# A state-space layer on eight cores: the projection for C in plain fp32 instead of three products of rounded parts

## The chip, the cores and the metric

The kernel runs on the eight cores of one Trainium2 chip. Every core computes its own 128 tokens of the output and the three 128-token blocks before them in its sequence (zeros where there are none), with no exchange between cores. The metric is device microseconds from start to end of the slowest core. A core has TensorE (matmuls, PE), VectorE (DVE), ScalarE (ACT), GpSimd (POOL), and SyncE (SP), which here only issues DMAs.

## The reference

What has to be computed, cut to what matters here (two sequences of 512 tokens, model width 512, 128 heads of 64 channels, 8 groups of 16 heads, state 128):

```
h = x * rsqrt(mean(x*x)) * norm_w
proj = h @ in_proj_w.T                   # gate 8192 | hidden 8192 | B 8x128 | C 8x128 | dt 128
hid, B, C = silu(causal_conv4(proj[hidden, B, C]))
dt = softplus(dt + dt_bias);  A = -exp(A_log) * dt
y = (C_i . B_j * exp(sum A)) applied to hid*dt   # within the block and across blocks
y = group_norm((y + Dp*hid) * silu(gate)) * gnorm_w
x = layernorm(x + x + y @ out_proj_w.T);  x = layernorm(x + x @ kernel + lora(x) + bias)
```

All inputs are fp32. C is needed only for the core's own 128 tokens, plus 4 tokens of history for the convolution: 132 columns. All other projections of a conv tile run over 512 columns.

## The kernel before

**Matmuls of rounded parts.** Operands of the large matmuls are split into two fp32r parts: high (`hTh`, `wch`, ...) is the value rounded by a copy into fp32r, low (`hTl`, `wcl`, ...) is what is left. `split3` (L366 to L370) adds three products into a PSUM bank: weights high by inputs high (L368), weights high by inputs low (L369), weights low by inputs high (L370). In the rows, for projections, these are `bank<-hTh,wch`, `bank<-hTl,wch` and `bank<-hTh,wcl`. The contraction over 512 takes four steps k, so one projection is twelve matmuls.

**Conv tiles.** There are 81 weight tiles of 128 output channels: tile 0 is dt, then ten per group: B, C, and eight of hidden channels. Tile m of group g is at place t = (m-1) mod 10; t = 0 is B, t = 1 is C. Each tile's weights (256 KB) pass through: SP loads them into one of four buffers `rawc` (L273); ACT copies them into the high part `wch` (`split_tile`, L671); POOL subtracts to get the low part `wcl` (`tile_lo`, L1168); PE projects (`project`). `wch` and `wcl` have three slots. Then ACT takes the first tap of the convolution out of the bank (L706), DVE adds three more (L896), ACT applies silu (L721). Hidden tiles are turned by PE against the identity (L422), and DVE scales them into `hd` (L913).

**Order.** Every engine's order is written out by hand: a loop over g and t, in which each engine does its share of tile n (PE is one to two tiles ahead), and the remaining work of group g-1, by slots: the product within the own block (L468, `within`), the product with the past (L454, `from_past`), C times B (L413, `turn_b`), the gate's turning (L489, `turn_gate`), and `project_out` of the groups before. ACT and POOL split three tiles ahead. SP issues loads six tiles ahead, and waits on `wc_lo` (tiles whose low part is done) before it overwrites a `rawc` buffer. All waits are semaphore counts: `proj` counts projected tiles, `taps` finished convolutions.

**Start.** PE keeps busy with matmuls on zeros (L580) while x arrives and is normed; ACT makes `hTh` (L799), DVE `hTl` (L1036). Projections 0 (dt), 1 (B) and 2 (C of group 0) follow, then a LoRA product (L548). From dt, ACT (L803 to L806) and DVE (a polynomial of ten steps, L1042 and L1049, then scans) make the decays. In ACT's order the split of tile 2 stands ahead of L803.

The change touches the SP loads, `project`, `split_tile`, `tile_lo`, and POOL's start.

Of the kernel before, what the change touches and what calls it, by code (L numbers as in the profile page):

```python
# [24 lines left out]
F32 = mybir.dt.float32  # L25
F32R = mybir.dt.float32r
ALU = mybir.AluOpType
ACT = mybir.ActivationFunctionType

P = 128  # L30
# [6 lines left out]
OWN = PRE * P  # L37
KD = D // P
GC = HPG * HD
CT = GC // P  # L40
NT = CT + 2
# [9 lines left out]
HIST = TAPS  # L51
NRAW, NW = 4, 3
# [3 lines left out]
NTILES = NG * NT  # L56
# [17 lines left out]
def build(nc, x, live, lora_gate, norm_w, w_tiles, w_gate, conv_tab, dt_bias, a_log, w_out,  # L74
          ffn_w, ffn_b, lora_a, lora_b, lora_as, lora_bs, ident, causal, rank_sel, cs_scr, ecs_scr, out):
    with ExitStack() as ctx:
        def sb(name, shape, dt=F32):
            return ctx.enter_context(nc.sbuf_tensor(name, shape, dt))

        def sem(name):  # L80
            return ctx.enter_context(nc.semaphore(name))
# [32 lines left out]
        hTh = sb("hTh", [P, KD, SEQ], F32R)  # L114
        hTl = sb("hTl", [P, KD, SEQ], F32R)
        rawc = sb("rawc", [P, NRAW, KD * P])
        wch = sb("wch", [P, NW, KD, P], F32R)
        wcl = sb("wcl", [P, NW, KD, P], F32R)
        rawg = sb("rawg", [P, 2, GC])
        wgh = sb("wgh", [P, KD, GC], F32R)  # L120
        wgl = sb("wgl", [P, KD, GC], F32R)
# [39 lines left out]
        s_nh, s_ssx, s_px, s_rx, s_xn, s_xT, s_hTh, s_hTl = (  # L161
            sem(n) for n in "s_nh s_ssx s_px s_rx s_xn s_xT s_hTh s_hTl".split())
# [5 lines left out]
            sem(n) for n in "s_la s_lb s_kern s_lsh s_sel s_ab s_abc s_weff s_weffs".split())  # L168

        ld_c = [sem(f"ld_c{i}") for i in range(NRAW)]  # L170
        ld_g = [sem(f"ld_g{i}") for i in range(2)]
        ld_o = [sem(f"ld_o{i}") for i in range(2)]
        ld_dec, ld_ecs = sem("ld_dec"), sem("ld_ecs")
# [3 lines left out]
        wc_hi, wc_lo, wg_hi, wg_lo, wo_hi, wo_lo = (  # L177
            sem(n) for n in "wc_hi wc_lo wg_hi wg_lo wo_hi wo_lo".split())

        proj, tap3, tap2, tap1, taps, silu, turn, hev, btk = (  # L180
            sem(n) for n in "proj tap3 tap2 tap1 taps silu turn hev btk".split())
# [14 lines left out]
        def need(engine, signal, count):  # L196

            if count > 0:
                engine.wait_ge(signal, count)
# [38 lines left out]
        def out_weights(w, wc, wg, q):  # L238


            if q == NG * NPAIR - 2:
                return wc[:, 0:2].rearrange("p s k n -> p (s k n)")
            if q == NG * NPAIR - 1:
                return wg[:, 0, :]
            return w[:, q % 2, :]

        def out_bank(g):
            return bank[1] if g == LAST else bank[5]

# [4 lines left out]
        def proj_bank(m):  # L254

            g, t = divmod(m - 1, NT)
            if m > 0 and t > NT - 3:
                return bank[6 + t - (NT - 2)]
            return bank[m % 2]
# [7 lines left out]
        def _(sp):  # L267
            def load_tile(m):

                if m > NTILES:  # L270
                    return
                need(sp, wc_lo, m - NRAW + 1)
                sp.dma_start(rawc[:, m % NRAW, :], w_tiles[m]).then_inc(ld_c[m % NRAW], 16)  # L273

            def load_gate(q):
                if q >= NG * KD:
# [88 lines left out]
        def _(pe):  # L365
            def split3(out_, wh, wl, xh, xl, first, last):  # L366

                nc.tensor.matmul(out_, wh, xh, start=first, stop=False)  # L368
                nc.tensor.matmul(out_, wh, xl, start=False, stop=False)  # L369
                return nc.tensor.matmul(out_, wl, xh, start=False, stop=last)  # L370

            def project(m):

                g, t = divmod(m - 1, NT)
                cols = slice(OWN - HIST, SEQ) if m > 0 and t == 1 else slice(0, SEQ)
                pe.wait_ge(wc_lo, m + 1)
                if m == 2:
                    pe.wait_ge(s_relu, 1)
                elif t == NT - 2:
                    pe.wait_ge(sgd_a, g + 1)  # L380
                elif m > 0 and t == NT - 1:
                    pe.wait_ge(sgd_b, g + 1)
                    need(pe, ylo, 2 * g)
                elif g > 0 and t < 2:
                    pe.wait_ge(taps, m - 4)
                    if t == 1:
                        need(pe, gsum, g - 1)
                elif m > 2:
                    pe.wait_ge(taps, m - 2)
                o = proj_bank(m)[:, 0:cols.stop - cols.start]  # L390
                for k in range(KD):
                    if m == 0:
                        pe.wait_ge(s_hTl, k + 1)
                    ins = split3(o, wch[:, m % NW, k, :], wcl[:, m % NW, k, :],
                                 hTh[:, k, cols], hTl[:, k, cols], k == 0, k == KD - 1)
                ins.then_inc(proj, 1)

# [188 lines left out]
            for c in range(NC):  # L586
                pe.wait_ge(s_xn, c + 1)
                for k in range(KD):
                    ins = nc.tensor.transpose(bank[k][:, c * P:(c + 1) * P],
                                              xn[:, c, k * P:(k + 1) * P], id_sb[:, :])  # L590
# [60 lines left out]
            for k in range(KD):  # L651
                ins = nc.tensor.transpose(bank[4][:, k * P:(k + 1) * P], acc[:, k * P:(k + 1) * P],
                                          id_sb[:, :])
# [4 lines left out]
            for k in range(KD):  # L658
                ins = nc.tensor.matmul(bank[5][:, :], x1T[:, k, :], weff[:, k, :],
                                       start=(k == 0), stop=(k == KD - 1))  # L660
# [3 lines left out]
        def _(act):  # L664
            def split_tile(m):

                if m > NTILES:
                    return
                act.wait_ge(ld_c[m % NRAW], 16 * (m // NRAW + 1))
                need(act, proj, m - NW + 1)  # L670
                nc.scalar.copy(wch[:, m % NW].rearrange("p k n -> p (k n)"), rawc[:, m % NRAW, :]  # L671
                               ).then_inc(wc_hi, 1)

            def split_gate(q):
# [5 lines left out]
            def split_out(q):  # L680

                hi = end_hi if q == NG * NPAIR - 1 else wo_hi
                if q == NG * NPAIR - 1:
                    act.wait_ge(ld_last[1], 16)
                    act.wait_ge(gate_a, NG)
                elif q == NG * NPAIR - 2:
                    act.wait_ge(ld_last[0], 16)
                    act.wait_ge(proj, NTILES)
                else:
                    act.wait_ge(ld_o[q % 2], 16 * (q // 2 + 1))  # L690
                    need(act, outp, q - 1)
                nc.scalar.copy(out_weights(woh, wch, wgh, q), raw_out(q)).then_inc(hi, 1)  # L692
# [132 lines left out]
            for g in range(NG):  # L825
                for t in range(NT):
                    n = g * NT + t
# [332 lines left out]
        def _(pool):  # L1160
            G = nc.gpsimd

            def tile_lo(m):
                if m > NTILES:
                    return
                pool.wait_ge(wc_hi, m + 1)
                need(pool, proj, m - NW + 1)
                G.tensor_tensor(wcl[:, m % NW].rearrange("p k n -> p (k n)"), rawc[:, m % NRAW, :],  # L1168
                                wch[:, m % NW].rearrange("p k n -> p (k n)").bitcast(F32), ALU.subtract
                                ).then_inc(wc_lo, 1)  # L1170

            def gate_lo(q):
# [73 lines left out]
                                      lg[:, k:k + 1].unsqueeze(2).to_broadcast([P, P // RANK, RANK]),  # L1246
                                      ALU.mult)
            ins.then_inc(s_sel, 1)
            tile_lo(2)
            tile_lo(3)  # L1250
            pool.wait_ge(s_v1, 1)
            tile_lo(4)
# [3 lines left out]
            for g in range(NG):  # L1256
                for t in range(NT):
                    n = g * NT + t
# [105 lines left out]
```

## Time and profile before

| | |
|---|---|
| three runs | 459.97, 462.88, 463.36 us; median 462.88 |
| the profiled execution | 461.65 us, its span on the slowest core (core 4) 459.9 us |
| spans of the eight cores | 456.3 to 459.9 us |
| granted TensorE clock | 0.993 to 0.999 of full speed |
| PE busy | 438.1 us, 95% of the span |
| DVE, ACT, POOL busy | 335.1, 322.1, 326.3 us |
| DMA | 73.25 MB, mean 159 GB/s |
| share of the chain that ended last | PE 80%, DVE 7%, DMA 4%, ACT 3% |

The profile is one execution on its slowest core. It says of each instruction when it began and how long it took, and of idle time what ended it. A matmul's duration overlaps the next one's, so what one costs is the distance between two starts. A plain fp32 matmul that isn't a transposition shows as two records: L413 is 32 matmuls in the program and 64 records in the trace. A group of instructions in a row of the timeline shows the time from the first start to the last end.

### The profile page before, as it was taken

Reading aid. Unit: us, or ns where it says so; the run is one execution under the profiler, and the core shown is the slowest. Engines: PE = TensorE matmul, PEld = TensorE weight load, DVE = VectorE, ACT = ScalarE, POOL = GpSimd, SP = SyncE. Lnnn points to the kernel's source line nnn. Section 1 sums busy time; section 2 is a strip of 40 time slices with the busy share of each in tenths; the row PEclk is TensorE's granted clock in tenths of the full one; section 3 lists DMA queues with packets and bytes.
Section 4 is the critical chain, followed back from the end, with each engine's and each line's share of the span. In section 5 each row is a group of like instructions: output and inputs, shape, how many; then the busy total and the mean of one; then the engine's idle time right before and its main releaser. Section 6 shows DMA issues by size and latency. Waiting matters only on the chain.

```text
span 459.9 us, 7339 instructions; the slowest of 8 cores (456.3 to 459.9 us)
## 1 busy us (share of the span) xinstructions
PE 438.1 (95%) x2492; PEld 360.5 (78%) x2492; DVE 335.1 (73%) x523; ACT 322.1 (70%) x548; POOL 326.3 (71%) x217
## 2 busy tenths in 40 slices
PE   6887999999999999999999999999999999999874
PEld 5645678888888888888888888888888888888752
DVE  2595598767886679667885798668876788667973
ACT  4536659758966698668965797659964896669630
POOL 5518533957895879857995889677995789577841
PEclk9999999999999999999999999999999999999999
DMA  8925964366455554457556644446436745651100
GB/s 196 303 98 162 310 143 151 116 229 182 138 162 191 159 172 144 129 193 187 156 162 226 166 159 146 176 147 197 138 114 229 183 138 165 224 133 52 48 23 23
DMA packets 33044, 73.25 MB, mean 159 GB/s; under 512 B 3472, under 2 KB 12064, under 8 KB 31600
## 3 DMA queue, kind: packets, MB, share of 16 engines
q1 hardware_dynamic: 32592, 72.18, 50.5%
q10 hardware_dynamic: 288, 0.52, 0.6%
q8 instruction: 20, 0.33, 0.3%
q0 software_dynamic: 128, 0.09, 0.2%
q14 instruction: 16, 0.13, 0.1%
HBM read 72.38 MB, written 0.39 MB: 158 GB/s over the span
## 4 chain that ended last, share of the span: by engine, by line
PE 80%; DVE 7%; DMA 4%; ACT 3%; issue 3%; POOL 1%; SPq 1%; POOLq 0%; DVEq 0%; ACTq 0%
PE bank L368 20%; PE bank L370 19%; PE bank L369 19%; PE bank L454 8%; PE bank L422 5%; PE bank L468 3%; DMA rawc<-w_tiles 3%; PE bank L489 1%; DVE conv L896 1%; DVE sg L1049 1%; PE bank L413 1%; DMA rawg<-w_gate 1%; POOL wgl L1175 1%; DVE ysv L957 1%; PE bank L559 1%
## 5 line engine op out<-in xcount | busy, mean ns | idle before, releaser
L896 DVE SCALAR_TENSOR_TENSOR conv<-bank,ctab,conv 128x511 f32<-128x511 f32 (+3 forms) x240 | 170.0, 708 | 60.5 <-ACT conv L706 53.6
L1168 POOL TENSOR_TENSOR wcl<-rawc,wch 128x512 fp32r<-128x512 f32 x81 | 109.2, 1349 | 68.7 <-ACT wch L671 59.5
L368 PE MATMUL bank<-hTh,wch 128*128 128x512 f32 (+1 forms) x324 | 127.5, 394 | 4.8 <-POOL wcl L1168 2.1
L370 PE MATMUL bank<-hTh,wcl 128*128 128x512 f32 (+1 forms) x324 | 123.4, 381 | 0.0
L369 PE MATMUL bank<-hTl,wch 128*128 128x512 f32 (+1 forms) x324 | 122.6, 378 | 0.0
L706 ACT ACTIVATE conv<-bank,ctab 128x512 f32<-128x512 f32 x80 | 59.6, 745 | 69.8 <-PE bank L370 69.8
L1181 POOL TENSOR_TENSOR wol<-rawo,woh 128x1024 fp32r<-128x1024 f32 x30 | 76.4, 2547 | 19.5 <-ACT woh L692 19.5
L1175 POOL TENSOR_TENSOR wgl<-rawg,wgh 128x1024 fp32r<-128x1024 f32 x32 | 76.8, 2403 | 9.5 <-ACT wgh L678 7.2
L368 PEld LDWEIGHTS bank<-hTh,wch 128*128 128x128 f32 x324 | 61.0, 188 | 20.2 <-issue 5.5
L370 PEld LDWEIGHTS bank<-hTh,wcl 128*128 128x128 f32 x324 | 61.0, 188 | 12.3
L369 PEld LDWEIGHTS bank<-hTl,wch 128*128 128x128 f32 x324 | 61.1, 189 | 10.3
L671 ACT CAST wch<-rawc 128x512 fp32r<-128x512 f32 x81 | 49.7, 614 | 4.3 <-DMA rawc<-w_tiles 4.3
L454 PE MATMUL bank<-gpast,hd 128*128 128x128 f32 x384 | 45.7, 276 | 0.3 <-DVE hd L913 0.3
L454 PEld LDWEIGHTS bank<-gpast,hd 128*128 128x128 f32 x384 | 44.1, 192 | 0.9 <-DVE hd L913 0.9
L913 DVE TENSOR_TENSOR hd<-bank,tmq 128x512 f32<-128x512 f32 x64 | 43.6, 682 | 0.2 <-PE bank L422 0.2
L721 ACT ACTIVATE conv<-conv 128x512 f32<-128x512 f32 x64 | 40.5, 633 | 0.9 <-DVE conv L896 0.8
L422 PE MATMUL bank<-id_sb,conv 128*128 128x128 f32 x256 | 38.7, 273 | 1.9 <-ACT conv L721 1.9
L422 PEld LDWEIGHTS bank<-id_sb,conv 128*128 128x128 f32 x256 | 31.0, 141 | 9.9 <-DVE hd L913 1.7
L678 ACT CAST wgh<-rawg 128x1024 fp32r<-128x1024 f32 x32 | 33.2, 1040 | 7.6 <-DMA rawg<-w_gate 4.1
L692 ACT CAST woh<-rawo 128x1024 fp32r<-128x1024 f32 x30 | 31.2, 1038 | 0.0
L937 DVE TENSOR_TENSOR dec<-dec,cbm 128x1024 f32<-128x1024 f32 x15 | 22.7, 1550 | 6.9 <-ACT dec L737 6.9
L368 PE MATMUL bank<-woh,ygh 128*128 128x512 f32 x60 | 26.0, 434 | 1.2 <-DVE ygl L984 1.2
(138 smaller groups left out, 645.2 us busy)
## 6 DMA issues: line engine op xcount, KB each, us to landing
rawc<-w_tiles SPq DMA_DIRECT2D x81, 256.0 KB, 3.5
rawg<-w_gate SPq DMA_DIRECT2D x32, 512.0 KB, 4.3
rawo<-w_out SPq DMA_DIRECT2D x30, 512.0 KB, 3.9
dec<-cs_scr SPq DMA_DIRECT2D x8, 1024.0 KB, 6.7
ecsb<-ecs_scr SPq DMA_DIRECT2D x16, 256.0 KB, 5.2
dec<-lora_a SPq DMA_DIRECT2D x1, 1024.0 KB, 12.0
ysv<-lora_b SPq DMA_DIRECT2D x1, 1024.0 KB, 12.0
weff<-ffn_w SPq DMA_DIRECT2D x1, 1024.0 KB, 9.4
```

Source lines behind the costliest of these rows:

```text
L368: nc.tensor.matmul(out_, wh, xh, start=first, stop=False)
L369: nc.tensor.matmul(out_, wh, xl, start=False, stop=False)
L370: return nc.tensor.matmul(out_, wl, xh, start=False, stop=last)
L422: ins = nc.tensor.transpose(o[:, c * P:(c + 1) * P], conv[:, n % NCV, c * P:(c + 1) * P], id_sb[:, :])
L454: ins = nc.tensor.matmul(past_bank(g, h)[:, j * P:(j + 1) * P], hd[:, c, cols], gpast[:, c * P:(c + 1) * P], start=(c == 0), stop=(c == PR ...
L671: nc.scalar.copy(wch[:, m % NW].rearrange("p k n -> p (k n)"), rawc[:, m % NRAW, :]).then_inc(wc_hi, 1)
L706: nc.scalar.activation(conv[:, n % NCV, 0:n_out], proj_bank(n + 1)[:, skip:skip + n_out], ACT.Identity, scale=tab(g, w + TAPS - 1), bias=t ...
L896: V.scalar_tensor_tensor(out=o, in0=i, scalar=tab(g, w + TAPS - 1 - s), in1=o, op0=ALU.mult, op1=ALU.add).then_inc(done, 1)
L913: V.tensor_tensor(hd[:, :, j * P:(j + 1) * P].rearrange("p c (h n) -> p c h n", h=2), o[:, :].rearrange("p (c h n) -> p c h n", c=NC, h=2) ...
L1168: G.tensor_tensor(wcl[:, m % NW].rearrange("p k n -> p (k n)"), rawc[:, m % NRAW, :], wch[:, m % NW].rearrange("p k n -> p (k n)").bitcast ...
L1175: G.tensor_tensor(wgl[:, k, :], rawg[:, q % 2, :], wgh[:, k, :].bitcast(F32), ALU.subtract).then_inc(wg_lo, 1)
L1181: G.tensor_tensor(out_weights(wol, wcl, wgl, q), raw_out(q), out_weights(woh, wch, wgh, q).bitcast(F32), ALU.subtract).then_inc(lo, 1)
```

## The change

C's weights are no longer split. They are loaded into two buffers of their own, `cw`, and multiplied in plain fp32 with `hTf`, the 132 needed columns of the normed input, which POOL adds together once from `hTh` and `hTl`. The other 73 tiles keep their three products; their places in `rawc`, `wch` and `wcl` are now counted without C's (`splits`, `used`). In the diff stand, in this order: buffers and counts, SP's `load_tile`, PE's `project`, ACT's `split_tile` (POOL's `tile_lo` changes alike), ACT's `split_out` (whose target there is slots 0 and 1 of `wch`), and POOL's start.

```diff
+        cw = sb("cw", [P, 2, KD * P])
+        hTf = sb("hTf", [P, KD, P + HIST])
...
+        def is_c(m):
+            return m > 0 and (m - 1) % NT == 1
+
+        def splits(m):
+            return m + 1 - (m - 2 + NT) // NT
+
+        def used(m):
+            n = m - NW
+            return n if n > 0 and any(is_c(j) for j in range(n + 1, m)) or is_c(n) else n + 1
...
-                need(sp, wc_lo, m - NRAW + 1)
-                sp.dma_start(rawc[:, m % NRAW, :], w_tiles[m]).then_inc(ld_c[m % NRAW], 16)
+                if is_c(m):
+                    g = m // NT
+                    need(sp, proj, m - 2 * NT + 1)
+                    sp.dma_start(cw[:, g % 2, :], w_tiles[m]).then_inc(ld_cw[g % 2], 16)
+                    return
+                need(sp, wc_lo, splits(m) - NRAW)
+                i = splits(m) - 1
+                sp.dma_start(rawc[:, i % NRAW, :], w_tiles[m]).then_inc(ld_c[i % NRAW], 16)
...
-                pe.wait_ge(wc_lo, m + 1)
+                if is_c(m):
+                    pe.wait_ge(ld_cw[g % 2], 16 * (g // 2 + 1))
+                else:
+                    pe.wait_ge(wc_lo, splits(m))
...
+                if m == 2:
+                    pe.wait_ge(s_hTf, 1)
                 for k in range(KD):
+                    if is_c(m):
+                        ins = nc.tensor.matmul(o, cw[:, g % 2, k * P:(k + 1) * P], hTf[:, k, :],
+                                               start=(k == 0), stop=(k == KD - 1))
+                        continue
+                    i = (splits(m) - 1) % NW
...
-                    ins = split3(o, wch[:, m % NW, k, :], wcl[:, m % NW, k, :],
+                    ins = split3(o, wch[:, i, k, :], wcl[:, i, k, :],
...
-                if m > NTILES:
+                if m > NTILES or is_c(m):
                     return
-                act.wait_ge(ld_c[m % NRAW], 16 * (m // NRAW + 1))
-                need(act, proj, m - NW + 1)
+                i = splits(m) - 1
+                act.wait_ge(ld_c[i % NRAW], 16 * (i // NRAW + 1))
+                need(act, proj, used(m))
...
-                    act.wait_ge(proj, NTILES)
+                    act.wait_ge(proj, NTILES + 1)
...
-            tile_lo(2)
+            pool.wait_ge(s_hTl, KD)
+            G.tensor_tensor(hTf[:, :, :], hTh[:, :, OWN - HIST:].bitcast(F32), hTl[:, :, OWN - HIST:].bitcast(F32),
+                            ALU.add).then_inc(s_hTf, 1)
```

How it moves instructions, at three places. First PE, in group 1, slot t = 1, between the product within the block and the turning of the last hidden tile of group 0. Before:

```order
L468 MATMUL bank<-dec,hd 64x128 [waits sgd_a,taps,hev,mm]
L468 MATMUL bank<-dec,hd 64x128 x7
L368 MATMUL bank<-hTh,wch 128x132 [waits taps,wc_lo]
L369 MATMUL bank<-hTl,wch 128x132
L370 MATMUL bank<-hTh,wcl 128x132
...
L422 MATMUL bank<-id_sb,conv 128x128 [waits silu,hev]
```

The three forms come four times, twelve matmuls. The change (lines of the changed kernel):

```order
L500 MATMUL bank<-dec,hd 64x128 [waits sgd_a,taps,hev,mm]
L500 MATMUL bank<-dec,hd 64x128 x7
L420 MATMUL bank<-hTf,cw 128x132 [waits taps,ld_cw1]
L420 MATMUL bank<-hTf,cw 128x132 x3
L454 MATMUL bank<-id_sb,conv 128x128 [waits silu,hev]
```

Twelve matmuls have become four, and the wait for POOL's low part has become one for the load; the neighbours stay.

Second ACT at the start, from the making of `hTh` to the first convolution. Before:

```order
L799 ACTIVATE hTh<-bank,nw 128x512 x3
L671 CAST wch<-rawc 128x512 [waits ld_c2]
L803 ACTIVATE sg<-bank,dtb 128x512 [waits proj]
L805 ACTIVATE sg<-sg 128x512 [waits s_abs]
L806 ACTIVATE sg<-bank,dtb 128x512
L671 CAST wch<-rawc 128x512 [waits proj,ld_c3]
```

The change:

```order
L832 ACTIVATE hTh<-bank,nw 128x512 x3
L836 ACTIVATE sg<-bank,dtb 128x512 [waits proj]
L838 ACTIVATE sg<-sg 128x512 [waits s_abs]
L839 ACTIVATE sg<-bank,dtb 128x512
L704 CAST wch<-rawc 128x512 [waits proj,ld_c2]
```

The split of tile 2, and its wait for that tile's load, no longer stand ahead of the work on dt; tile 3's split follows as before, now from buffer 2.

Third POOL at the start. Before, then the change:

```order
L1244 TENSOR_TENSOR lsel<-rsel,lg 128x128 x3
L1168 TENSOR_TENSOR wcl<-rawc,wch 128x512 [waits wc_hi]
L1168 TENSOR_TENSOR wcl<-rawc,wch 128x512 [waits proj,wc_hi]
```

```order
L1278 TENSOR_TENSOR lsel<-rsel,lg 128x128 x3
L1284 TENSOR_TENSOR hTf<-hTh,hTl 128x528 [waits s_hTl]
L1202 TENSOR_TENSOR wcl<-rawc,wch 128x512 [waits proj,wc_hi]
```

The addition of `hTf` has taken the place of tile 2's low part.

## Rows read from the trace of the kernel before

**Rows 1.** The page: busy time of each engine (share of the span), instructions.

```profile
PE 438.1 (95%) x2492; PEld 360.5 (78%) x2492; DVE 335.1 (73%) x523; ACT 322.1 (70%) x548; POOL 326.3 (71%) x217
```

**Rows 2.** Windows: one group; length; PE, PEld, DVE, ACT, POOL busy (instructions); clock.

```profile
190.40:240.90 50.50, 50.50 (x301) 42.92 (x300) 38.15 (x60) 38.40 (x66) 40.11 (x25) 1.00 0.57 167
```

**Rows 3.** Timeline of PE in group 2: start, length, what; C's twelve matmuls and neighbours.

```profile
127.40 1.10 PE L468 MATMUL bank<-dec,hd 128*64 128x128 f32 x16
128.43 0.33 PE L368 MATMUL bank<-hTh,wch 128*128 128x132 f32 x1
128.59 0.28 PE L369 MATMUL bank<-hTl,wch 128*128 128x132 f32 x1
...
129.82 0.62 PE L422 MATMUL bank<-id_sb,conv 128*128 128x128 f32 x4
...
134.42 0.60 PE L489 MATMUL bank<-id_sb,sg 128*128 128x128 f32 x4
```

**Rows 4.** Timeline of PE: runs of plain fp32 records, 512 and 128 columns.

```profile
21.87 3.65 PE L548 MATMUL bank<-dec,lsel 128*128 128x512 f32 x8
37.90 1.16 PE L413 MATMUL bank<-cT,bT 128*128 128x128 f32 x8 [0.92 <-ACT cT L721]
87.14 1.05 PE L413 MATMUL bank<-cT,bT 128*128 128x128 f32 x8
```

**Rows 5.** Timeline of PE: three products of rounded parts at 512 columns.

```profile
86.46 0.39 PE L368 MATMUL bank<-hTh,wch 128*128 128x512 f32 x1
86.69 0.39 PE L369 MATMUL bank<-hTl,wch 128*128 128x512 f32 x1
```

**Rows 6.** Timeline in group 2: what PE needs next comes from ACT, POOL, DVE.

```profile
127.85 0.63 ACT L721 ACTIVATE conv<-conv 128x512 f32<-128x512 f32 x1
...
126.55 2.39 POOL L1181 TENSOR_TENSOR wol<-rawo,woh 128x1024 fp32r<-128x1024 f32 x1 [0.46 <-ACT woh L692]
...
132.75 0.69 DVE L943 TENSOR_TENSOR ysv<-bank,ysv 128x512 f32<-128x512 f32 x1
```

**Rows 7.** Timeline in group 1: PE's turning of the gate, which waits for DVE.

```profile
83.90 0.66 PE L489 MATMUL bank<-id_sb,sg 128*128 128x128 f32 x4 [0.36 <-DVE ysv L943]
```

**Rows 8.** The costliest lines: POOL's low parts and ACT's high parts of tiles.

```profile
L1168 POOL TENSOR_TENSOR wcl<-rawc,wch 128x512 fp32r<-128x512 f32 x81 | 109.2, 1349 | 68.7 <-ACT wch L671 59.5
L671 ACT CAST wch<-rawc 128x512 fp32r<-128x512 f32 x81 | 49.7, 614 | 4.3 <-DMA rawc<-w_tiles 4.3
```

**Rows 9.** Timeline of the start, core 4: dt's chain, POOL, and PE's wait.

```profile
15.84 0.74 DVE L1036 SCALAR_TENSOR_TENSOR hTl<-bank,nw,hTh 128x512 fp32r<-128x512 f32 x1
17.35 0.39 PE L370 MATMUL bank<-hTh,wcl 128*128 128x512 f32 x1
17.91 0.62 ACT L671 CAST wch<-rawc 128x512 fp32r<-128x512 f32 x1 [2.35 <-DMA rawc<-w_tiles]
18.43 0.68 ACT L803 ACTIVATE sg<-bank,dtb 128x512 f32<-128x512 f32 x1
20.28 3.94 DVE L1049 SCALAR_TENSOR_TENSOR sg<-sg 128x512 f32<-128x512 f32 x4
20.50 0.30 PE L368 MATMUL bank<-hTh,wch 128*128 128x132 f32 x1
20.95 1.27 POOL L1168 TENSOR_TENSOR wcl<-rawc,wch 128x512 fp32r<-128x512 f32 x1 [1.04 <-ACT wch L671]
26.36 3.59 DVE L1049 SCALAR_TENSOR_TENSOR sg<-sg 128x512 f32<-128x512 f32 x5
26.59 0.47 PE L368 MATMUL bank<-hTh,wch 128*128 128x512 f32 x1 [1.08 <-DVE conv L896]
```

**Rows 10.** The chain of waits: start, length, what; the load of a gate's weights.

```profile
39.30 5.85 DMA rawg<-w_gate
```

**Rows 11.** Timeline of ACT at the start, core 1 (span 458.8 us).

```profile
15.89 0.62 ACT L671 CAST wch<-rawc 128x512 fp32r<-128x512 f32 x1 [0.71 <-DMA rawc<-w_tiles]
17.41 0.69 ACT L803 ACTIVATE sg<-bank,dtb 128x512 f32<-128x512 f32 x1 [0.90 <-PE bank L370]
```

More of the change, by code:

```diff
@@ L170, in build @@
         ld_c = [sem(f"ld_c{i}") for i in range(NRAW)]
+        ld_cw = [sem(f"ld_cw{i}") for i in range(2)]
+        s_hTf = sem("s_hTf")
         ld_g = [sem(f"ld_g{i}") for i in range(2)]
@@ L665, in split_tile @@
             def split_tile(m):
-                if m > NTILES:
+                if m > NTILES or is_c(m):
                     return
-                act.wait_ge(ld_c[m % NRAW], 16 * (m // NRAW + 1))
-                need(act, proj, m - NW + 1)
-                nc.scalar.copy(wch[:, m % NW].rearrange("p k n -> p (k n)"), rawc[:, m % NRAW, :]
+                i = splits(m) - 1
+                act.wait_ge(ld_c[i % NRAW], 16 * (i // NRAW + 1))
+                need(act, proj, used(m))
+                nc.scalar.copy(wch[:, i % NW].rearrange("p k n -> p (k n)"), rawc[:, i % NRAW, :]
                                ).then_inc(wc_hi, 1)
@@ L1163, in tile_lo @@
             def tile_lo(m):
-                if m > NTILES:
+                if m > NTILES or is_c(m):
                     return
[L1166 to L1169, printed above, removed]
+                i = splits(m) - 1
+                pool.wait_ge(wc_hi, i + 1)
+                need(pool, proj, used(m))
+                G.tensor_tensor(wcl[:, i % NW].rearrange("p k n -> p (k n)"), rawc[:, i % NRAW, :],
+                                wch[:, i % NW].rearrange("p k n -> p (k n)").bitcast(F32), ALU.subtract
                                 ).then_inc(wc_lo, 1)
```

## The prediction, made before the changed kernel ran

> **What bounds the kernel now.** I read the page first: PE is busy 438.1 of the 459.9 us, ACT, POOL and DVE some 70% [rows 1]. The windows say where the other 22 us lie: in a group of the middle, 190.40 to 240.90 us, PE is busy for all 50.50 us, while DVE, ACT and POOL have 10 to 12 us to spare [rows 2]. So from about 84 us to the tail a microsecond taken off PE's stream is a microsecond of the kernel, and one taken off ACT or POOL is nothing, as long as no hand-over becomes late. At the start this is turned round: PE waits, and the chain that ended last runs through dt's work on ACT and DVE and then through a load of gate weights [rows 9, 10]. In group 1 there is one more place where PE waits, 0.36 us for DVE before it turns the gate [rows 7].
>
> **What C costs now.** A matmul's price is the distance between two starts. C's first matmul starts at 128.43, the turning behind its twelfth at 129.82: 1.39 us [rows 3]. That is 0.16 us for the first, which comes behind the 64-column products of L468 with an empty array, and about 0.112 us for each of the others. The products of 512 columns stand 0.23 us apart [rows 5]. A quarter of the columns thus costs not a quarter of the time but half: a narrow product of rounded parts is dear here, and this is what the change can gain from.
>
> **What C will cost.** The nearest rows are plain fp32 with 128 columns, L413: eight records (four matmuls). At 87.14, behind running matmuls, they take 1.05 us; less the last one's own length of 0.28 us, which the next overlaps, seven distances are 0.77 us, 0.11 each. At 37.90, into an array that stood empty, they take 1.16 us, 0.11 more [rows 4]. C will be four matmuls, so eight records too, of 132 columns, behind L468, where the array is empty [rows 3]. Hence 1.16 - 0.28 + 0.11 = 0.99 us to the next start. For 132 columns in place of 128 I add at most 3%, and take 1.00. The other end is checked by the wide case: eight records of 512 columns take 3.65 us, so about 0.43 us each or 0.84 ns a column [rows 4]; 132 columns make 0.11, the same as the 128-column rows. The gain per C tile is 1.39 - 1.00 = **0.39 us**; the bounds are 0.36 (all eight at 3% more and 0.03 for the switch) and 0.51 (no empty array, 0.88 us).
>
> In these rows a record of 132 rounded columns costs as much as a record of 128 plain ones, so twelve records against eight decide. The Trainium skill, page "FP8 and Floating Point Precision", section "TensorE Precision Notes", says that true fp32 takes four passes through the array (high by high, high by low, low by high, low by low). By that rule taken alone three single passes become four and a C tile costs a third more, 1.85 us for 1.39, where the sum above has 1.00. At 512 columns the trace agrees (two records of 0.43 us against 0.23 for one product); at 132 the distance of 0.112 us between products speaks against it.
>
> **How often it counts.** There are eight C tiles. That of group 0 (start 20.50) is followed by a LoRA product and then by a wait of 1.08 us for DVE's convolution [rows 9]: its 0.39 us makes that wait longer, gain 0. That of group 1 is followed by the wait of 0.36 us before the turned gate [rows 7]: DVE sets that moment, coming from B's convolution and not C's, so the wait becomes 0.75 us, gain 0. Six are left, groups 2 to 7: 6 x 0.39 = **2.3 us** (2.2 to 3.1).
>
> **Whether the hand-overs hold there.** Behind C come, in PE's order, with what each needs and when it was ready [rows 3, 6]: the last hidden tile's turning at 129.82, for ACT's silu, done 128.48, 1.34 us early; then a piece of `project_out`, for POOL's low part, done 128.94; then, one projection later, the gate's turning at 134.42, for DVE's sum, done 133.44, 0.98 us early. The last is the tightest. PE comes 0.39 us sooner to each, and 0.59 us are left. These engines also lose work just ahead, so they are rather earlier. If the cover were gone, each group would keep only what is left of it.
>
> **ACT and POOL.** ACT loses eight copies of 0.614 us, 4.9 us, POOL eight subtractions of 1.349, 10.8 us [rows 8], and gets one addition over 528 columns, some 1.4 us by the same row. In the middle they cost nothing because PE is full. The addition `hTf` can begin when DVE's `hTl` is done, 16.58, and is done by about 18.0; project(2) wants it at 20.50 [rows 9]. Cover 2.5 us; without it project(2) would be late, and PE would run into its own 1.08 us of waiting first.
>
> **SP's queue.** The number and size of loads are the same. C's load waits for a projection nearly two groups old, so it never holds the queue. The other loads wait for the low part of the fourth split tile before, which with C left out lies the same or further back, never nearer: no new wait in any queue. Tiles 4 and 6 are asked for earlier at the start, and share the wires with what else is under way. Behind ld_cw in place of wc_lo PE waits for less. `split_out` now needs the last projection, but stands in ACT's order behind that tile's silu, which needs it anyhow.
>
> **The start.** On core 4 ACT stood 2.35 us waiting for tile 2's load and then copied it, 17.91 to 18.53, and only then took dt, at 18.43. Project(0)'s last matmul had ended at 17.74 [rows 9]. With the copy gone dt's chain starts at about 17.78: 0.65 us sooner. On core 1 the copy was over at 16.51, long before the projection ended, and ACT waited for PE: gain 0 [rows 11]. Only the core that ended last has this delay, and its chain then goes through a load that takes 5.85 us [rows 10] and that a sooner start may or may not bring sooner. Bounds 0 and 0.65; I take 0.3, since it is a matter of chance which core is late.
>
> **The sum.** 461.65 - 2.3 - 0.3 = 459.05 us for the profiled execution (span 459.9 and 1.75 around it). That execution lies 1.2 us under the median of the three runs, 462.88; from there the sum is 460.3. I take the middle, **459.7**; the rivals below start from the middle of the two times before, 462.3.
>
> **The rivals.**
> 1. *The wait takes the gain.* DVE's sum before the gate's turning was 0.98 us early in group 2 and 0.36 us late in group 1 [rows 3, 6, 7]. If a group's hand-overs are in truth tighter than one group shows, PE stops there as in group 1 and the six gains shrink to near nothing. For it: PE's 100% hides how near each one is. Against: the windows show no trace of a stop in any group of the middle. Time: 462.3 - 0.3 = 462.0. Chance 0.12.
> 2. *The start gives more.* In DVE's polynomial the first four steps take 3.94 us, the last five 3.59, or 0.72 each: the four lost 1.1 us, and POOL's subtraction for tile 3 runs among them, at 20.95 for 1.27 us [rows 9]. If dt's earlier chain and POOL's shorter list part the two, DVE saves 1.1 us, on top of the whole 0.65. Against: the split of tile 3 keeps its place behind L806, so both move together. Time: 462.3 - 2.3 - 1.75 = 458.2. Chance 0.10.
> 3. *Plain fp32 is the dearer form (slower).* Place: the same eight records of each C tile. The change decides for slower from 1.39 / 8 = 0.174 us a record on. If a record of 132 columns took 0.224 us, twice what the 128-column rows show, say because the width beyond 128 makes it two pieces, a tile would cost 1.79 us, 0.40 more than now, in the seven groups from 1 to 7, where PE's stream is full or near it: +2.8 us, 462.3 - 0.3 + 2.8 = 464.8. This is how the four passes of the precision page would show. Against it: 132 is only 4 over 128, and the 512-column records are straight multiples by column. Chance 0.05.
> 4. *It doesn't do what it says*: the order of both programs shows the four matmuls, so a chance of 0.01, within rival 1's time.
>
> The forecast itself, a gain of 2.2 (2.2 and 0) to 3.75 us (3.1 and 0.65), has 0.72.
>
> **Range and chances.** The forecast's own range from both starting points is 457.9 to 460.7; the runs shown differ by 3.4 us among themselves, so a median of a few moves by about 1 us. Reaching to rivals 1 and 2 and half of that microsecond below gives 457.4 to 462.2; beyond it lie rival 3 and a bad draw of runs. One per cent is 4.6 us, about what a measurement of this kernel tells from no change. The forecast gives 0.7% and rival 1 0.1%, both within it; rival 2 comes to 0.9 to 1% and is counted half to either side of the line. Faster by over 1%: 0.10, half of it rival 2, half the forecast in a lucky draw; slower by over 1%: 0.03, from rival 3, whose 0.5% needs a bad draw or a still dearer record; within: 0.87.
>
> **What would show it.** In the changed profile: C's records 0.11 us apart, 1.00 us from the first to the turning behind it; groups of the middle 50.1 us long with PE busy throughout; the gate's turning of group 1 waiting 0.75 us; dt's first activation right behind project(0) on every core; ACT and POOL some 5 and 9 us less busy. Wrong would be: records of more than 0.12 us, a new wait of PE at the gate's turning or the piece of `project_out` in groups 2 to 7, or an idle PE ahead of project(2).

## The result and the profile after

The changed kernel takes **460.85 us** (median of 20 executions; lowest 457.71) against 463.16 us (lowest 459.97) for the kernel before, beside which it ran. The ratio is 0.9951, with a 95% interval of 0.9930 to 0.9972. The prediction had 459.7 us, from a middle of 462.3 before: a ratio of 0.9944. A second measurement in a later job gave 0.9954 (0.9923 to 0.9985). The profiled execution took 460.57 us, span 458.8, on core 2. (A few executions of every kernel are disturbed and some per cent longer; they are in these two medians, but in no ratio here.)

The page of after answers to [rows 1] and [rows 8]. Busy time by engine, then the costliest lines of POOL and ACT (number of instructions | busy us, mean ns of one | idle before):

```profile
PE 438.7 (96%) x2460; PEld 360.9 (79%) x2460; DVE 335.6 (73%) x523; ACT 317.6 (69%) x540; POOL 316.8 (69%) x210
...
L1202 POOL TENSOR_TENSOR wcl<-rawc,wch 128x512 fp32r<-128x512 f32 x73 | 98.4, 1348 | 72.1 <-ACT wch L704 62.9
...
L704 ACT CAST wch<-rawc 128x512 fp32r<-128x512 f32 x73 | 44.7, 612 | 2.4 <-DMA rawc<-w_tiles 2.4
```

Eight low parts and eight high parts are gone: ACT is 4.5 us less busy, POOL 9.5. PE runs 32 records fewer, eight tiles of four. Its busy sum on this core is no smaller, since it contains matmuls at a lower clock (below); on core 0, which had none, it fell from 437.5 to 434.6 us. The distances between starts say what C gave. PE in group 2, the place of [rows 3]:

```profile
128.44 1.09 PE L500 MATMUL bank<-dec,hd 128*64 128x128 f32 x16
129.47 1.17 PE L420 MATMUL bank<-hTf,cw 128*128 128x132 f32 x8
130.47 0.60 PE L454 MATMUL bank<-id_sb,conv 128*128 128x128 f32 x4
...
135.04 0.60 PE L521 MATMUL bank<-id_sb,sg 128*128 128x128 f32 x4
```

C is one row of eight records. The turning behind it starts 130.47 - 129.47 = 1.00 us later, where [rows 3] has 129.82 - 128.43 = 1.39. Over groups 1 to 7 and all cores this distance is 1.004 us, against 1.394 to 1.396 before. From C to the gate's turning it is 5.57 us in place of 5.99. No wait stands in brackets, and from 128 to 400 us no core's PE waits.

The windows answer to [rows 2]. Columns: length, then PE, PEld (weight loads), DVE, ACT and POOL busy (instructions), granted clock, DMA's busy share, GB/s. The first window is that of [rows 2]; the second is as long as a group, from one C to the next (229.40 to 279.37), and lies 0.24 us later:

```profile
190.40:240.90 50.50, 50.50 (x301) 42.98 (x300) 38.41 (x61) 38.29 (x65) 39.32 (x24) 1.00 0.59 167
229.64:279.61 49.97, 49.97 (x296) 42.44 (x296) 37.91 (x60) 37.77 (x65) 38.78 (x24) 1.00 0.59 169
```

PE is still busy through the whole of it. A group from C to C takes 49.97 us; before it was 50.44 on the same measure (mean of all cores). Nothing waits in the middle, so the gain there is whole.

In group 1 a wait was forecast to swallow the gain. PE's timeline there, the place of [rows 7]:

```profile
79.75 1.17 PE L420 MATMUL bank<-hTf,cw 128*128 128x132 f32 x8
80.76 0.60 PE L454 MATMUL bank<-id_sb,conv 128*128 128x128 f32 x4
81.67 0.47 PE L390 MATMUL bank<-hTh,wch 128*128 128x512 f32 x1 [0.32 <-DVE conv L929]
```

PE now stops for 0.32 us before the next projection, for DVE's convolution. The wait at the gate's turning stays: 0.33 to 0.36 us over the cores, 0.31 to 0.37 before. From C of group 1 to C of group 2 it is 49.71 us, against 49.78 before: the 0.39 us are gone, as forecast, one place earlier than forecast.

### Where the time went

Spans of the slowest cores, 459.9 us (core 4) and 458.8 (core 2), cut at C's starts:

| stretch | before | after | difference |
|---|---|---|---|
| start to C of group 1 | 78.64 | 79.75 | +1.1 |
| C of group 1 to C of group 2 | 49.78 | 49.71 | -0.07 |
| five periods, to C of group 7 | 252.3 | 249.8 | -2.5 |
| last C to PE's last stage | 69.67 | 69.24 | -0.43 |
| from there to the issue of the output | 7.02 | 7.05 | 0 |
| issue of the output to the end | 2.42 | 3.2 | +0.8 |

Two of these are not the change's matmuls: the start, and the output's transfer.

**The start** of core 2 shows why that core was last. Windows (same columns), two stretches of project(0) and a later one, then the rows of project(0):

```profile
13.74:16.87 3.13, 3.12 (x7) 2.46 (x8) 1.83 (x3) 0.81 (x2) 1.24 (x2) 0.50 0.98 329
17.24:20.91 3.67, 3.67 (x17) 3.00 (x16) 1.12 (x2) 2.40 (x4) 0.03 (x1) 1.00 0.99 321
51.96:67.09 15.13, 15.13 (x52) 9.98 (x51) 11.66 (x13) 7.65 (x12) 4.92 (x3) 0.81 0.86 236
```

```profile
13.74 0.77 PE L390 MATMUL bank<-hTh,wch 128*128 128x512 f32 x1 [2.22 <-DVE hTl L1069]
14.31 0.63 PE L391 MATMUL bank<-hTl,wch 128*128 128x512 f32 x1
14.74 0.63 PE L392 MATMUL bank<-hTh,wcl 128*128 128x512 f32 x1
...
17.47 0.40 PE L390 MATMUL bank<-hTh,wch 128*128 128x512 f32 x1
17.70 0.40 PE L391 MATMUL bank<-hTl,wch 128*128 128x512 f32 x1
```

Core 2's PE had stood idle 2.22 us for its inputs. The granted clock was then 0.50, the 1.2 GHz level, and products of 512 columns stood 0.43 us apart, until it was back at 1.00 (2.4 GHz) and they stood 0.23 apart. On core 0, after an idle time of 0.79 us, the clock was 1.00 from the first product, and project(0) took 2.97 us in place of 4.58. Core 2 lost time a second time: from 51.96 to 67.09 us, behind ten us in which its PE was busy for nine, it had a granted clock of 0.81, and products of 512 columns stood 0.26 us apart. Core 0 had 1.00 in that stretch.

The distance from the first product of project(0) to C of group 1 holds both losses. It was 66.0 us on core 2; 64.8 on core 3 (0.50 from 38.6 to 42.0 us and 0.81 from 51.8 to 66.9); 64.4 on core 1 (0.50 in project(0)); and 62.4 to 62.9 on the other five. Before, it was 62.3 to 62.6 us on six cores, 63.4 on core 1 and 63.9 on core 4, the last. Over the whole span cores 1, 2 and 3 now had mean clocks of 0.994, 0.989 and 0.987, the other five 0.996 to 0.998. Which core is slowest differs from execution to execution.

The part forecast for the start did come. ScalarE took dt 0.04 us behind the end of project(0) on all cores, waiting for PE and no longer for a load; before, core 4 did so 0.69 us behind it [rows 9]. On core 2:

```profile
18.36 0.69 ACT L836 ACTIVATE sg<-bank,dtb 128x512 f32<-128x512 f32 x1 [3.82 <-PE bank L392]
```

That core's delay is gone, and the clock made another core last. The cores that had not been late did not start sooner: 62.4 to 62.9 us against 62.3 to 62.6.

**The output's transfer** of 256 KB landed 2.01 to 2.05 us after its issue before, and 2.34 to 2.83 after. The prediction has no term for it. The list of transfers (last column: us to landing), first of core 6 before, then of core 6 after:

```profile
out<-acc SPq DMA_DIRECT2D x1, 256.0 KB, 2.0
```

```profile
out<-acc SPq DMA_DIRECT2D x1, 256.0 KB, 2.8
```

### The profile page after: what moved, and what is told of

Read it like the earlier page. It is cut to its first block, busy times and chain, and to the rows that moved or that the text cites. A ratio compares the mean times of both kernels' runs of the same rounds, so it can differ in the third digit from the quotient of the medians.

```text
span 458.8 us, 7246 instructions; the slowest of 8 cores (453.4 to 458.8 us)
## 1 busy us (share of the span) xinstructions
PE 438.7 (96%) x2460; PEld 360.9 (79%) x2460; DVE 335.6 (73%) x523; ACT 317.6 (69%) x540; POOL 316.8 (69%) x210
## 4 chain that ended last, share of the span: by engine, by line
PE 81%; DVE 7%; issue 3%; ACT 3%; POOL 2%; DMA 2%; SPq 0%; POOLq 0%; DVEq 0%; ACTq 0%
PE bank L390 20%; PE bank L392 19%; PE bank L391 19%; PE bank L486 8%; PE bank L454 5%; PE bank L500 3%; DMA alog<-a_log 2%; POOL wgl L1209 2%; PE bank L521 1%; DVE conv L929 1%; DVE sg L1082 1%; PE bank L420 1%; PE bank L445 1%; DVE ysv L990 1%; PE bank L591 1%
## 5 line engine op out<-in xcount | busy, mean ns | idle before, releaser
L1202 POOL TENSOR_TENSOR wcl<-rawc,wch 128x512 fp32r<-128x512 f32 x73 | 98.4, 1348 | 72.1 <-ACT wch L704 62.9
L390 PE MATMUL bank<-hTh,wch 128*128 128x512 f32 x292 | 119.2, 408 | 5.7 <-DVE hTl L1069 2.2
L392 PE MATMUL bank<-hTh,wcl 128*128 128x512 f32 x292 | 115.2, 394 | 0.0
L391 PE MATMUL bank<-hTl,wch 128*128 128x512 f32 x292 | 115.0, 394 | 0.0
L390 PEld LDWEIGHTS bank<-hTh,wch 128*128 128x128 f32 x292 | 55.5, 190 | 20.0 <-issue 5.7
L392 PEld LDWEIGHTS bank<-hTh,wcl 128*128 128x128 f32 x292 | 55.4, 190 | 12.3
L391 PEld LDWEIGHTS bank<-hTl,wch 128*128 128x128 f32 x292 | 55.7, 191 | 10.5
L704 ACT CAST wch<-rawc 128x512 fp32r<-128x512 f32 x73 | 44.7, 612 | 2.4 <-DMA rawc<-w_tiles 2.4
L454 PE MATMUL bank<-id_sb,conv 128*128 128x128 f32 x256 | 38.6, 274 | 1.1 <-ACT conv L754 1.1
```

The source lines that it names most:

```text
L454: ins = nc.tensor.transpose(o[:, c * P:(c + 1) * P], conv[:, n % NCV, c * P:(c + 1) * P], id_sb[:, :])
L704: nc.scalar.copy(wch[:, i % NW].rearrange("p k n -> p (k n)"), rawc[:, i % NRAW, :]).then_inc(wc_hi, 1)
L1202: G.tensor_tensor(wcl[:, i % NW].rearrange("p k n -> p (k n)"), rawc[:, i % NRAW, :], wch[:, i % NW].rearrange("p k n -> p (k n)").bitcast ...
```

## The experiments

Two theories stood against each other on C itself. **Theory A:** at 132 columns any record, rounded or plain, costs a floor of about 0.11 us, so only the count (12 against 8) matters, and with more columns the plain form loses. **Theory B:** there is no floor. A narrow rounded product costs as much per column as a plain record, twice what a wide one costs: half the columns then cost half, and at 256 columns a rounded product costs 0.22 us. Further questions were the worth of what ScalarE and GpSimd no longer do, the start, and the output's transfer.

### Is there a floor? C in two halves of 66 columns

In the kernel before (24 products per tile) and in the changed one (16 records). The edits, drawn together:

```diff
+for h in range(2):
+    part = slice(h * 66, (h + 1) * 66)
+    for k in range(KD):
+        # before: split3(o[:, part], ...); after: matmul(o[:, part], cw..., hTf[:, k, part])
```

> The kernel before, with C's projection done in two halves of 66 columns: 24 products of rounded parts in place of 12, same result. Theory A, every matmul with a 128x128 weight load has a floor of about 0.11 us between starts and the columns don't matter below it: C takes 24 x 0.112 + 0.05 = 2.74 us from its first start to the turning behind it. Rival B, a narrow rounded product pays two cycles a column: half the columns, half the distance, 24 x 0.057 + 0.05 = 1.4 us, as before.

> The changed kernel, with C's four plain fp32 matmuls done in two halves of 66 columns: eight matmuls, 16 records. Theory A (a floor of 0.11 us a record, set by the weights): 16 x 0.112 + 0.10 = 1.9 us. Rival B (two cycles a column): 1.0 us, as in the changed kernel.

The rounded form took 2.70 us for 24 products, 0.112 each. The plain form took 1.83 to 1.84 us for 16 records. PE's timeline, rounded (the first of 24, the last two, and the turning behind them) and then plain:

```profile
127.31 0.30 PE L368 MATMUL bank<-hTh,wch 128*128 128x66 f32 x1
...
129.79 0.28 PE L369 MATMUL bank<-hTl,wch 128*128 128x66 f32 x1
129.90 0.28 PE L370 MATMUL bank<-hTh,wcl 128*128 128x66 f32 x1
130.01 0.66 PE L431 MATMUL bank<-id_sb,conv 128*128 128x128 f32 x4
```

```profile
125.33 2.00 PE L422 MATMUL bank<-hTf,cw 128*128 128x66 f32 x16
127.16 0.60 PE L458 MATMUL bank<-id_sb,conv 128*128 128x128 f32 x4
```

Half the columns do not make a record cheaper: at 66 columns as at 132 both forms stand at the floor, 0.11 us from start to start.

### Where do the forms cross? C over 256 columns

```diff
+WIDE = 256
+PAD = WIDE - P - HIST
-cols = slice(OWN - HIST, SEQ) if m > 0 and t == 1 else slice(0, SEQ)
+cols = slice(SEQ - WIDE, SEQ) if m > 0 and t == 1 else slice(0, SEQ)
```

> The kernel before, with C's projection over 256 columns instead of 132 (124 more tokens in front, not used). Theory A (floor of 0.11 us, above it one cycle a column, 256 / 512 of 0.226 us = 0.113): 12 x 0.113 + 0.05 = 1.4 us, no more than for 132 columns. Rival B (two cycles a column when narrow): 12 x 0.216 = 2.6 us.

> The changed kernel, with C's plain matmuls over 256 columns. Both theories: 0.84 ns a column and record, 8 x 0.216 + 0.1 = 1.8 us, so above the 1.4 us that theory A gives the rounded products at this width: the exchange would turn from a gain of 0.39 to a loss of 0.4 us a tile. Under rival B it would still be a gain of 0.8 us.

PE's timeline, rounded (the first of twelve, the last, and the turning behind it), then plain:

```profile
125.11 0.38 PE L370 MATMUL bank<-hTh,wch 128*128 128x256 f32 x1
...
126.51 0.28 PE L372 MATMUL bank<-hTh,wcl 128*128 128x256 f32 x1
126.63 0.60 PE L424 MATMUL bank<-id_sb,conv 128*128 128x128 f32 x4
```

```profile
125.12 1.99 PE L422 MATMUL bank<-hTf,cw 128*128 128x256 f32 x8
126.95 0.60 PE L456 MATMUL bank<-id_sb,conv 128*128 128x128 f32 x4
```

| columns of C | rounded, 12 products | plain, 8 records |
|---|---|---|
| 132 | 1.39 us | 1.00 us |
| 256 | 1.53 us | 1.83 us |

At 256 columns the order is turned round. A rounded product still costs 0.12 us, close to the floor; a plain record costs 0.22 us. The groups follow: 50.53 to 50.60 us rounded, 50.79 to 50.91 plain; the spans of the cores, one execution of each, were 456.3 to 459.2 against 459.1 to 461.5 us. Theory A holds, B falls. The crossing lies between 132 and 256 columns.

The Trainium skill, page "FP8 and Floating Point Precision", section "TensorE Precision Notes", counts true fp32 as four passes. At 256 columns the trace comes near to that: 1.83 us against 1.53, a factor of 1.20 where four passes against three make 1.33. At 132 columns the measurement decides against it: 1.00 against 1.39.

### What is the relief of ScalarE and GpSimd worth? The splits of C kept

C's tile is still rounded and split, into buffers that nothing reads. The two instructions (their waits are left out):

```diff
+nc.scalar.copy(dh[:, :], cw[:, g % 2, :]).then_inc(d_hi, 1)
+G.tensor_tensor(dl[:, :], cw[:, g % 2, :], dh[:, :].bitcast(F32), ALU.subtract).then_inc(d_lo, 1)
```

> The changed kernel, in which ACT and POOL still split C's weights (0.61 us and 1.35 us a tile) into buffers that nobody reads. Theory: the gain is TensorE's alone, so ratio to before as for the changed kernel, 0.995, and groups of the middle 49.97 to 50.0 us. Rival: a part of the 0.47 us a group that was gained against 0.39 predicted comes from the 0.08 us of less traffic of ACT and POOL; then the groups come back to 50.05 us. Second rival: the splits held up hand-overs; then PE shows waits in the middle.

Ratio 0.9957 (0.9929 to 0.9986), against 0.9954 for the changed kernel in the same job. C 1.004 us, groups 49.97 us, as without them. One thing differed that was not expected: the output landed 2.04 to 2.07 us after its issue, as before the change. The ratio contains that as well, so the relief is read from the stretch in front of it: from the last C to the output's issue it was 76.24 to 76.30 us with the splits kept and 76.22 to 76.34 without (the control below). So some 14 us of work taken off two engines are worth nothing that can be measured, and what was gained up to the output's issue is PE's.

### The changed kernel once more

> The changed kernel once more, as a control beside the next three on the same chip: ratio to the kernel before 0.993 to 0.997; groups of the middle 49.97 us against 50.44; C 1.004 us. The output's transfer, which landed 2.0 us after its issue before and 2.35 to 2.83 us after the change: if that belongs to the changed program it is above 2.3 again on every core; if it belongs to the run or the chip it may be 2.0 here.

Ratio 0.9954 (0.9923 to 0.9985), median 458.73 us against 461.07. Groups 49.96 us, output landing 2.35 to 2.77 us. The start of its eight cores ended (C of group 1) at 75.96 us on average, against 77.17 in the first profile of the same program: this is the spread that hides 0.3 us.

### The start: dt held back, and GpSimd held back

```diff
 split_tile(2)
+act.wait_ge(ld_cw[0], 16)
 act.wait_ge(proj, 1)
```

> The changed kernel, in which ACT waits for the load of tile 2 ahead of dt again, as before, only without the copy. It tells what freeing ACT's queue at the start was worth. Theory of the prediction: 0 on cores where tile 2 has landed when project(0) ends (seven of eight in the trace before), up to 0.1 to 0.65 us where it hasn't; ratio to before 0.995 to 0.996, not to be told from the changed kernel. Rival: the load is late on more cores in other executions, and the ratio is 0.997 or more.

Ratio 0.9968 (0.9937 to 0.9998), beside 0.9954. ScalarE took dt 0.10 us behind project(0) on most cores, in place of 0.04, and 0.30 us on core 0, the only one where tile 2 landed later (16.74) than project(0) ended (16.46). The delay of 0.69 us did not come back in this profile. It exists where a load is late, and it was hardly late here. The profiles of the five programs that split C's weights ahead of dt show it on four of 40 cores (0.23, 0.51, 0.69 and 0.96 us). The size of this term stays below what can be measured.

Rival 2 had named another loss at the start: DVE's polynomial runs while GpSimd subtracts [rows 9]. Here GpSimd begins tile 3 only after the polynomial:

```diff
+pool.wait_ge(s_poly, 5)
 tile_lo(3)
```

> The changed kernel, in which POOL waits with tile 3's low part until DVE has done the first five steps of dt's polynomial. Theory: POOL's subtraction stops a DVE step whose operands all lie in SBUF (four steps took 3.94 us, 0.72 each elsewhere), and DVE's taps, which read a bank, are not stopped. Then the first five steps take 1.07 us less, project(3) starts 1.07 us sooner, and the kernel is about 1 us faster than the changed one (ratio to before 0.993). Rival 1: the lost time only moves to the taps (2.31 us grow by 1). Rival 2: the start is bound by the loads of gate weights behind it, and nothing of it arrives at group 1.

Timelines of core 6, the changed kernel in the same job and then this one:

```profile
18.09 3.94 DVE L1082 SCALAR_TENSOR_TENSOR sg<-sg 128x512 f32<-128x512 f32 x4
18.75 1.27 POOL L1202 TENSOR_TENSOR wcl<-rawc,wch 128x512 fp32r<-128x512 f32 x1 [2.30 <-ACT wch L704]
```

```profile
20.75 2.87 DVE L1082 SCALAR_TENSOR_TENSOR sg<-sg 128x512 f32<-128x512 f32 x4
...
23.70 1.28 POOL L1202 TENSOR_TENSOR wcl<-rawc,wch 128x512 fp32r<-128x512 f32 x1 [4.60 <-DVE sg L1082]
```

The same four steps took 2.87 us in place of 3.94. PE's wait ahead of project(3) fell from between 1.02 and 1.14 us to 0.07, and from C of group 0 to C of group 1 it took 55.9 us (mean of the cores) in place of 57.0: the 1.1 us arrived. Ratio 0.9910 (0.9877 to 0.9943), median 456.77 us, 2 us under the changed kernel; of these the mechanism explains 1.1, and the rest is within the intervals. Rival 2's mechanism was real; the change simply does not trigger it, because GpSimd's subtraction and DVE's polynomial kept their places to each other.

### The same stall in the tail

In the tail, on the chain that ends last, two additions whose operands both lie in SBUF took long beside GpSimd's subtractions. The stall suggested a test: let DVE leave the outer stages' sum in the PSUM bank in the last group, so that the next addition reads one operand from the bank. GpSimd begins tile 3 later here too. Of the edit:

```diff
-V.tensor_tensor(ysum[:, hs(h)], bank[6 + h][:, :], ysum[:, hs(h)], ALU.add
+V.tensor_tensor(bank[6 + h][:, :] if g == LAST else ysum[:, hs(h)],
+                bank[6 + h][:, :], ysum[:, hs(h)], ALU.add
...
-V.tensor_tensor(yv[:, hs(h)], yv[:, hs(h)], ysum[:, hs(h)], ALU.add)
+V.tensor_tensor(yv[:, hs(h)], bank[6 + h][:, :], yv[:, hs(h)], ALU.add)
```

> tile3_later (GpSimd begins its share of tile 3 of hT only after VectorE's polynomials), and in the last group VectorE leaves the sum of the outer stages in the PSUM bank that it read it from, so that the last two additions read one operand from the bank. Theory: VectorE's steps with all operands in SBUF are held up by GpSimd's subtractions (2.75 and 2.13 us for two steps that take 0.68 us alone, 2.27 for one of 1.34), those that read a bank are not; the two additions come to 0.7 us each, the end comes about 2 us sooner than in tile3_later unless GpSimd's last product bounds it first, and the ratio to the kernel before is near 0.986 or 0.987. Rival, the two additions wait for something else (ScalarE's or TensorE's last results): they stay at 2 us and more or the wait moves ahead of them, and the ratio is that of tile3_later, 0.991.

Core 6, DVE and POOL, first with the sum in SBUF (tile3_later), then in the bank:

```profile
427.19 0.68 DVE L976 TENSOR_TENSOR ysv<-bank,ysv 128x512 f32<-128x512 f32 x1
...
428.54 5.12 POOL L1215 TENSOR_TENSOR wol<-rawo,woh 128x1024 fp32r<-128x1024 f32 x2
428.69 2.74 DVE L990 TENSOR_TENSOR ysv<-ysv 128x512 f32<-128x512 f32 x1
...
434.35 2.42 POOL L1215 TENSOR_TENSOR wcl<-rawg,wch 128x1024 fp32r<-128x1024 f32 x1 [0.68 <-ACT wch L725]
...
435.19 2.12 DVE L990 TENSOR_TENSOR ysv<-ysv 128x512 f32<-128x512 f32 x1
```

```profile
425.68 4.69 POOL L1215 TENSOR_TENSOR wol<-rawo,woh 128x1024 fp32r<-128x1024 f32 x2
425.82 0.68 DVE L990 TENSOR_TENSOR ysv<-bank,ysv 128x512 f32<-128x512 f32 x1
...
430.33 2.40 POOL L1215 TENSOR_TENSOR wcl<-rawg,wch 128x1024 fp32r<-128x1024 f32 x1
...
431.38 0.69 DVE L990 TENSOR_TENSOR ysv<-bank,ysv 128x512 f32<-128x512 f32 x1
```

Both additions fall to 0.68 and 0.69 us though GpSimd works beside them as before. From the last C to the end it takes 76.65 to 76.92 us, against 79.0 to 79.6 in the changed kernel. Ratio to the kernel before 0.9855 (0.9813 to 0.9898), median 454.32 us against 461.53, as expected. This is better than both kernels of the comparison.

### What sets the output's landing?

Three more semaphores exist in the changed kernel, so the one that the output's transfer signals has another number, and it has another one again with the splits kept. Theory: the number. Three kernels add unused semaphores and no instruction, the first to the changed kernel, the second to the kernel before, the third to tail_bank:

```diff
+spare = [sem(f"spare{i}") for i in range(2)]   # 3 in the kernel before
```

> The kernel after, with two semaphores allocated ahead of the one that the last output transfers signal, and used by nobody; no instruction is added. Theory: the landing time of the last output transfer goes with the number of its semaphore. In the kernel before (numbers 210 and 211) the transfer took 2.01 to 2.05 us from issue to landing, in the kernel after (213 and 214) 2.34 to 2.83, in the kernel that keeps the splits of C (215 and 216) 2.04 to 2.07. Expected: 2.0 to 2.1 us on all cores, C 1.00 us, groups 49.97 us, and a span some 0.3 to 0.8 us shorter than the after kernel's. Rival, the landing differs from run to run or by where something else lies: 2.3 to 2.8 us as in the kernel after.

> The kernel before, with three unused semaphores allocated ahead of the one that the last output transfers signal, so that it gets the number that it has in the kernel after; no instruction is added. Theory of the semaphore's number: the landing takes 2.3 to 2.8 us from issue in place of 2.01 to 2.05, and the rest stays (C 1.39 us, groups 50.44). Rival, the change itself (the fp32 products, or what ScalarE and GpSimd no longer do) makes the landing longer: it stays at 2.01 to 2.05 us here.

> tail_bank with the two unused semaphores of after_two_semaphores. By the theory of the semaphore's number the output transfer lands 2.0 to 2.1 us after its issue in place of 2.3 to 2.8, and the kernel is 0.3 to 0.8 us faster than tail_bank: ratio to the kernel before about 0.985. By the rival it is tail_bank again, within 0.2 us.

The theory falls, both ways. With two more semaphores the landing took 2.34 to 2.81 us, as after; in the kernel before with three more 2.01 to 2.17, as before; in the third 2.39 to 2.79, and its ratio was 0.9881 (0.9837 to 0.9924), no better than 0.9855. (The single times of the first two, 461.99 and 460.13 us, follow the start of their slowest core, not the semaphore.) Over all profiles the landing goes with one thing: in the five programs in which C's tiles are split it is 2.0 to 2.2 us, in the nine without it is 2.3 to 2.8. That they go together is not yet a cause. Which part of those splits matters was not tried, and no engine's work stands beside the transfer. **This stays open.**

## Where the prediction was right, and where its steps missed

- **C's cost, 1.00 us**: measured 1.004. The nearest rows (plain fp32 at 128 columns, and the 0.11 us for an empty array) gave it exactly. C of group 0 stands behind products of 512 columns and took 0.90 us, which bears out the 0.11. The lower bound of the gain was a little high: its own terms give 0.34 us, not 0.36.
- **Group 0 gives nothing**: right. On cores 5 and 6 the wait ahead of project(3) grew from 0.72 to 1.14 and 1.15 us, and from C to project(3) it was 5.65 us before and 5.63 and 5.64 after.
- **Six groups count**: right. On the size, each of the five full periods gave 0.47 us where the step has 0.39 (mean of the cores), and the last one, measured to PE's last stage, 0.43: 2.8 us where the sum has 2.3. Between the two slowest cores it is 2.9. 0.39 is C; 0.025 lie in the turning behind it; the rest lies in hundredths over the group. It does not come from the relief of ACT and POOL, since the groups took 49.96 us with the splits kept too; what gave it was not settled. This term of the sum was 0.5 us too small.
- **Group 1 gives nothing**: right, 0.07 us. The step named the wrong place: a new wait of 0.32 us before the next projection, where the prediction had the gate's turning wait 0.75. Both are for DVE, which sets the pace of group 1.
- **Hand-overs hold, rival 1 false**: no wait of PE in the middle groups.
- **Relief of ACT and POOL worth 0**: shown by keeping the splits, up to the output's issue.
- **The start, 0.3 us**: this step failed as a number. Its mechanism shows in the trace (0.69 us became 0.04), but the sum takes it as a gain of the slowest core and says nothing of the clock, which moved the slowest core's start by more than the term and the other way (+1.1 us in the profiled pair). Holding ScalarE back cost nothing that can be told from zero.
- **Not foreseen**: the output's landing, 0.3 to 0.8 us longer. In the ratio it about cancels the 0.5 us that the groups gave above the sum, and 0.9951 is as near to 0.9944 in part because of this: that is luck.
- **Rival 3 (plain is dearer)**: false at 132 columns, where a record costs 0.11 us; at 256 it costs 0.22, and the plain form is the dearer one.

## What to carry to other kernels

Before trading one form of product for another, read the distance between starts at the very width in question: at 66 and 132 columns the count of records set the price, and at 256 a plain record already cost nearly twice a rounded one. A gain on a full TensorE is the distance times the groups in which it has no wait; look for the waits group by group, not in the mean. When DVE's operands all lie in SBUF and GpSimd is subtracting beside it, put one operand in PSUM or move GpSimd's step: the two together gave more here (ratio 0.9855 against 0.9954) than the change itself.

## What the runs showed of the hardware

- **A floor of 0.11 us between starts** of matmuls with 128 x 128 weights, for 66 and 132 columns, rounded or plain; 256 rounded columns take 0.12, 256 plain ones 0.22, 512 rounded ones 0.23.
- **DVE with all operands in SBUF waits for GpSimd, and GpSimd for it.** An addition over 512 columns took 2.74 and 2.12 us beside GpSimd's subtractions and 0.68 and 0.69 with one operand in a bank. The first of them began at 428.69 and ended at 431.43, 0.55 us behind the end of the subtraction beside it (428.54 to 430.88); the second ended 0.54 us behind its subtraction. GpSimd's next subtraction (from 430.84) took 2.82 us where it took 2.36 with the sum in the bank. The Trainium skill, page "SBUF — State Buffer", section "SBUF: two separate sides", says that GpSimd and a DVE instruction with two SBUF inputs take one pair of ports in turn, each for its whole instruction. The trace agrees: the addition and the subtractions ended one behind the other.
- **The granted clock differed from core to core in one execution**: in project(0) 0.50 on core 2, whose PE had stood idle 2.22 us, and 1.00 on core 0, where it had stood 0.79 us; from 52 to 67 us 0.81 on cores 2 and 3 and 1.00 on core 0.
- **The landing of the same 256 KB** takes 2.0 to 2.2 or 2.3 to 2.8 us. It goes with the program, and what in it decides was not found.
